# Token selection moved from a stage of its own into the batches of attention, three batches ahead

## The edit

Selection has no stage of its own any more. The first three batches (AHEAD) are chosen in a short prologue, and the batch b+3 is chosen while attention is at batch b, at fixed rows of the body: VectorE takes statistics in row 3, means in row 4 and dot products in row 5; GpSimd computes the scores of the batch (`sel_score`, nine small instructions, the inverse root by a power and one Newton step) between k_again and q_scaled 1; ScalarE spreads them in row 10; TensorE turns them in row 11 into bank 4, which is free between the two halves of the values; VectorE counts in rows 14, 15 and 18 and forms the places in row 18; and GpSimd scatters after hn_make. TensorE must not write bank 4 before the counting has read it, so it waits for `place_ready` at row 19, and the value products of the first half begin at row 19 instead of 18. x comes in a ring of three batches (`xr`), from which the rows are scattered directly; the copy into `x_out` is gone. gamma, beta, w and b come packed in one transfer. In the prologue VectorE clears vp, prob, qh and kT, which GpSimd did; GpSimd does the constants that are needed later after the first batch's queries (`later_consts`); and of the first batch's queries only group 0 is split before row 0, the others in rows 1, 5 and 8. `half` has 128 partitions instead of 88.

```diff
@@ constants, ring, packed weights
-GROUPS = 8
-BG = B // GROUPS
-STAT = BG * TPP
-X_RING = 4
+X_RING = 3
+
+AHEAD = 3
...
+TOK = {"gamma": C, "beta": C, "w": C, "b": 1}
...
-        xe = alloc(sel, "xe", [NP, B * TPP * XW])
...
+        xr = alloc(att, "xr", [NP, X_RING, TPP, XW])
+        tokp = alloc(att, "tokp", [NP, sum(TOK.values())])
...
@@ places in the rows of a batch
-        AV = (18, 4)
-        VALUES_OUT = (22, 7)
+        AV = (19, 4)
+        VALUES_OUT = (23, 7)
+
+        STATS, MEANS, DOTS, WIDE, TURN, RANK = 3, 4, 5, 10, 11, (14, 15, 18)
+
+        FIRST_HALVES = {1: 1, 2: 5, 3: 8}
...
+            own += [(b, g, j) for g, at in FIRST_HALVES.items() for j in range(2) if at + behind == r and this and not prev]
@@ SyncE
-            for g in range(GROUPS):
-                for b in range(g * BG, g * BG + BG):
-                    sp.dma_start(xe4[:, b, :, 0:C], xv[:, b]).then_inc(x_loaded[g], 16)
+
+            def load_rows(s):
+                sp.dma_start(xr[:, s % X_RING, :, 0:C], xv[:, s]).then_inc(x_loaded[s % X_RING], 16)
+
+            load_rows(0)
+            sp.dma_start(tokp[:], tok).then_inc(tok_loaded, 16)
+            load_rows(1)
             sp.dma_start(early[:], early_w).then_inc(w_loaded, 16)
+            load_rows(2)
             sp.dma_start(late[:], late_w).then_inc(w_loaded, 16)
...
-            for s in range(X_RING):
-                sp.wait_ge(scattered[s], 16 * TPP * (B // X_RING))
+            def chosen(s):
+                sp.wait_ge(scattered[s % X_RING], 16 * TPP * (s // X_RING + 1))
+
+            chosen(0)
             load_x(0)
+            load_rows(X_RING)
+            chosen(1)
             sp.wait_ge(hn_ready, 1)
             load_x(1)
+            load_rows(X_RING + 1)
...
                 if nxt2:
+                    chosen(b + 2)
                     sp.wait_ge(hn_ready, b + 2)
                     load_x(b + 2)
+                if b + 2 + X_RING < B:
+                    load_rows(b + 2 + X_RING)
@@ GpSimd
-            with pool.Fori(0, B // X_RING) as i:
-                for s in range(X_RING):
-                    pool.wait_ge(place_ready, X_RING * i + s + 1)
...
+            for s in range(AHEAD):
+                sel_score(s)
+            scatter(0)
...
+            scatter(1)
...
             pool.sem_inc(prep_ready, 1)
+            scatter(2)
...
+                if b + AHEAD < B:
+                    sel_score(b + AHEAD)
+                if nxt:
                     q_scaled(b + 1, 1)
...
+                if b + AHEAD < B:
+                    scatter(b + AHEAD)
                 if prev:
+                    if b == 1:
+                        pool.wait_ge(ids_zeroed, 16 * (BLANKS + 2))
                     send_ids(b - 1)
 
             hn_make(0)
-            hn_make(1)
-            pool.wait_ge(ids_zeroed, 16 * (BLANKS + 2))
             pool.wait_ge(w_loaded, 32)
             pool.wait_ge(qs_ready, 1)
-            for g in range(NG):
+            q_scaled(0, 0)
+            k_again(0, 0)
+            q_scaled(0, 1)
+            hn_make(1)
+            for g in range(2, NG):
                 q_scaled(0, g)
-                if g == 0:
-                    k_again(0, 0)
+            later_consts()
@@ ScalarE
+            def wide(s):
+                act.wait_ge(score_ready, s + 1)
+                wait(act, rows_ready, s)
+                nc.scalar.activation(sc_wide[:], score[:, s % X_RING].unsqueeze(2).to_broadcast([NP, TPP, NP]), ACT.Copy).then_inc(wide_ready, 1)
...
+                    if b + AHEAD < B and r == WIDE:
+                        wide(b + AHEAD)
...
-            for g in range(NG):
-                for j in range(2):
-                    q_hi(0, g, j)
+            for j in range(2):
+                q_hi(0, 0, j)
@@ TensorE
+                    if b + AHEAD < B and r == TURN:
+                        wait(pe, oT_ready, 2 * b)
+                        turn_scores(b + AHEAD, VALUES)
+                    if b + AHEAD < B and r == AV[0]:
+                        pe.wait_ge(place_ready, b + AHEAD + 1)
...
@@ VectorE
-            for g in range(GROUPS):
-                dve.wait_ge(x_loaded[g], 16 * BG)
-                stat(g)
...
+            dve.memset(vp[:], 0.0)
+            dve.memset(prob[:], 0.0)
+            dve.memset(qh[CB:CA, 3, :].bitcast(F32), 0.0)
...
+                row, own = bank[at][0:NP, 0:N], score[:, s % X_RING, t:t + 1]
+                rank_c.mark(dve.tensor_scalar(junk[:, 0, :], row, own, 0.0, ALU.is_gt, ALU.add, accum_out=above[:, t:t + 1]))
+                rank_c.mark(dve.scalar_tensor_tensor(out=junk[:, 1, :], in0=row, scalar=own, in1=earlier[:, t, :],
+                                                    op0=ALU.is_equal, op1=ALU.mult, accum_out=equal[:, t:t + 1]))
...
+            for s in range(AHEAD):
+                row_stats(s)
+                row_means(s)
+                row_dots(s)
+            dve.wait_ge(consts_ready, 1)
+            choose(0)
+            dve.wait_ge(w_loaded, 32)
             dve.tensor_scalar(bqk[:, 0:2], bqk[:, 0:2], SCALE, None, ALU.mult).then_inc(bq_ready, 1)
...
             ins.then_inc(w_lo_ready, 1)
+            for s in range(1, AHEAD):
+                choose(s)
```

More of the change, by code:

```diff
@@ L527, in _ @@
                                        pattern=[[-1, 128]], channel_multiplier=1))
+            ch.link(pool.memset(half[:], -0.5))
+            ch.link(pool.memset(earlier[:], 1.0))
+            for t in range(TPP):
+                ch.link(pool.affine_select(out=earlier[:, t, :].rearrange("p (a q) -> p a q", a=TPP),
+                                           in_=earlier[:, t, :].rearrange("p (a q) -> p a q", a=TPP),
+                                           compare_op=ALU.is_gt, fill=0.0, base=t,
+                                           pattern=[[-1, TPP], [-TPP, NP]], channel_multiplier=TPP))
@@ new lines, in scatter @@
+            def scatter(s):
+                wait_apart(pool, place_ready, s + 1, pool_passed)
+                for t in range(TPP):
+                    pool.indirect_dma_start(out=xs, out_offset=bass.IndirectOffsetOnAxis(ap=place[:, s % X_RING, t:t + 1], axis=0),
+                                            in_=xr[:, s % X_RING, t, :], in_offset=None).then_inc(scattered[s % X_RING], 16)
+            for s in range(AHEAD):
+                sel_score(s)
+            scatter(0)
+            ch.link(pool.memset(qs[:], 0.0))
@@ L1243, in _ @@
-            rank(0, True)
-            with dve.Fori(1, B // X_RING) as i:
-                rank(i)
-            find_place(B - 1, X_RING - 1)
-            dve.wait_ge(prep_ready, 1)
-            dve.wait_ge(w_loaded, 32)
+            ch.mark(dve.memset(kT[CB:CA, :].bitcast(F32), 0.0))
+            ch.sync()
+            dve.memset(prob[96:128, :, 0:KEEP], 1.0)
+            for parity in range(2):
+                at = (4 * parity + 3) * KEEP
+                for row in BL_ROWS:
+                    ins = dve.memset(kT[row:row + 1, at:at + KEEP].bitcast(F32), 1.0)
@@ new lines, in row_dots @@
+            def row_dots(s):
+                stat_c.sync()
+                wait(dve, dots_ready, s)
+                for t in range(TPP):
+                    ins = dve.scalar_tensor_tensor(out=parts[:, t, :], in0=xr[:, s % X_RING, t, 0:C], scalar=xr[:, s % X_RING, t, C:C + 1],
+                                                   in1=gw[:], op0=ALU.subtract, op1=ALU.mult, accum_out=dots[:, s % X_RING, t:t + 1])
+                    if t < TPP - 1:
+                        stat_c.mark(ins)
+                ins.then_inc(dots_ready, 1)
+                stat_c.end()
@@ L1252, in hnT_lo, with find_place @@
+            def find_place(s):
+                rank_c.sync(dve_passed)
+                rank_c.end()
+                dve.scalar_tensor_tensor(out=place[:, s % X_RING], in0=above[:], scalar=row0[:, s:s + 1], in1=equal[:],
+                                         op0=ALU.add, op1=ALU.add).then_inc(place_ready, 1)
             def hnT_lo(b):
@@ L1428, in _ @@
             ins.then_inc(w_lo_ready, 1)
+            for s in range(1, AHEAD):
+                choose(s)
+            dve.wait_ge(prep_ready, 2)
             hnT_lo(0)
```

302 lines of the change are left out of this document (128 added, 174 removed).

## What the kernel has to compute

```python
# 1 selection: keep 262 of 375 tokens of each batch, in the order of their scores
xn = (x - mean) * rsqrt(var + 1e-5) * gamma + beta
scores = einsum('bnd,d->bn', xn, w) + b
_, idx = top_k(scores, 262)
h = take_along_axis(x, idx)
# 2 talking-heads attention, 12 heads of 16
q, k, v = split(layernorm(h) @ w_qkv + b_qkv)
a = softmax(mix(q @ k.T * 16**-0.5, w_l) + b_l)
h = h + (mix(a, w_w) + b_w) @ v @ w_proj + b_proj
# 3 mixture of 8 experts, the best 2 of each token
h = h + sum over the 2 experts of weight * (silu(n @ Wg.T) * (n @ Wu.T)) @ Wd.T   # n = layernorm(h)
```

## Where the time went without the edit

| | us |
|---|---|
| three runs, median (lowest to highest) | 2889.11 (2888.63 to 2890.48) |
| the profiled execution | 2890.45 |
| its span in the trace | 2888.7 |
| PE / PEld / DVE / ACT / POOL busy, share of the span | 87% / 79% / 52% / 58% / 56% |

### Its profile

One profiled execution on the slowest core, in us unless ns is written; L12 is line 12 of the kernel. 1 busy time (PEld: TensorE's weight loads), 2 busy tenths in 40 slices (PEclk: granted clock), 3 DMA queues, 4 the chain that ended last, 5 costly groups with the idle time before them and its releaser, 6 DMA issues.

```text
span 2888.7 us, 70385 instructions
## 1 busy us (share of the span) xinstructions
PE 2498.8 (87%) x21633; PEld 2271.9 (79%) x21634; DVE 1493.1 (52%) x5132; ACT 1677.9 (58%) x4940; POOL 1611.5 (56%) x1788
## 2 busy tenths in 40 slices
PE   0121799999999999999999999983999999999998
PEld 0011799898998889989898988982888888888887
DVE  6873656566565655656566565645333333333332
ACT  0121778778787777877778787764333333333333
POOL 1377456666666666666666666642444444444444
PEclk9999999999999999999999999995999999999999
DMA  3221000000010000000000000016222222222222
GB/s 104 82 66 47 9 17 21 17 23 17 17 23 14 23 17 18 23 15 22 17 22 19 17 21 17 21 42 225 38 36 38 35 36 37 36 37 35 38 35 31
DMA packets 124243, 101.69 MB, mean 35 GB/s; under 512 B 48387, under 2 KB 113136, under 8 KB 123872
## 3 DMA queue, kind: packets, MB, share of 16 engines
q0 software_dynamic: 42032, 41.71, 8.8%
q1 hardware_dynamic: 81968, 56.83, 7.0%
HBM read 59.15 MB, written 39.05 MB: 34 GB/s over the span
## 4 chain that ended last, share of the span: by engine, by line
PE 71%; ACT 11%; issue 6%; POOL 4%; SPq 3%; DVE 2%; DMA 2%; ACTq 0%; POOLq 0%; DVEq 0%
PE bank L1118 17%; PE bank L992 13%; PE bank L981 13%; PE bank L1134 9%; PE bank L1006 5%; ACT prob L810 4%; PE bank L959 3%; PE bank L1016 3%; PE bank L1127 3%; SPq L438 3%; POOL xs L579 3%; ACT wz L816 2%; ACT pT L824 2%; PE bank L968 1%; ACT qh L805 1%
## 5 line engine op out<-in xcount | busy, mean ns | idle before, releaser
L981 PE MATMUL bank<-kT,qh 128*120 128x262 f32 x4320 | 733.7, 300 | 15.2 <-DVE qh L1263 7.7
L992 PE MATMUL bank<-wz,prob 121*88 121x120 f32 x5184 | 678.7, 266 | 36.3 <-ACT wz L816 28.7
L992 PEld LDWEIGHTS bank<-wz,prob 121*88 121x88 f32 x5184 | 584.7, 156 | 69.2 <-ACT wz L816 69.2
L1287 DVE TENSOR_REDUCE nmax<-bank 120x1 f32<-120x262 f32 x864 | 367.9, 426 | 458.9 <-PE bank L981 447.5
L981 PEld LDWEIGHTS bank<-kT,qh 128*120 128x120 f32 x4320 | 570.3, 184 | 41.9 <-issue 41.7
L824 ACT ACTIVATE pT<-bank 88x360 f32<-88x360 f32 (+1 forms) x864 | 402.2, 466 | 304.5 <-PE bank L992 302.3
L618 POOL TENSOR_TENSOR q_full<-qs,late 128x840 f32<-128x840 f32 (+1 forms) x256 | 403.2, 1596 | 190.0 <-DVE qh L1263 161.2
L1118 PE MATMUL bank<-wgu,x_hi 128*128 x1242 | 464.6, 428 | 1.5 <-DVE x_lo L1483 1.4
L899 ACT ACTIVATE sg<-bank 128x256 f32<-128x256 f32 x414 | 159.2, 384 | 522.0 <-PE bank L1118 522.0
L810 ACT ACTIVATE prob<-bank,nmax 120x262 f32<-120x262 f32 x864 | 406.2, 470 | 6.0 <-DVE nmax L1287 5.8
L719 POOL DMA_INDIRECT out<-yo,to_row x138 | 220.9, 1601 | 334.0 <-DVE yo L1496 308.9
(11 more groups left out here) (180 smaller groups left out, 3478.5 us busy)
## 6 DMA issues: line engine op xcount, KB each, us to landing
xe<-x SPq DMA_DIRECT2D x32, 281.2 KB
wgu<-WgT SPq DMA_DIRECT2D x8, 768.0 KB, 12.8
wgu<-WuT SPq DMA_DIRECT2D x8, 768.0 KB, 14.1
wd<-WdT SPq DMA_DIRECT2D x1, 4608.0 KB, 28.7
x_in<-xs SPq DMA_DIRECT2D x32, 133.4 KB
x_res<-xs SPq DMA_DIRECT2D x32, 132.0 KB
out<-hres SPq DMA_DIRECT2D x32, 132.0 KB
n_rows<-n SPq DMA_DIRECT2D x32, 132.0 KB
```

The source lines that it names most:

```text
L981: ins = pe.matmul(score_bank(r)[0:ROWS, 0:KEEP], qh[:, q, ROWS * r:ROWS * r + ROWS], kT[:, (4 * odd + k) * KEEP:(4 * odd + k + 1) * KEEP], ...
L992: ins = pe.matmul(turned_bank(b, r)[0:TILE, H * n * t:H * n * (t + 1)].rearrange("p (h q) -> p h q", h=H), prob[0:ROWS + 1, (b * RT + r) % ...
L1287: dve.tensor_reduce(nmax[0:ROWS, r:r + 1], score_bank(r)[0:ROWS, 0:KEEP], AX.X, ALU.max, negate=True).then_inc(max_done, 1)
```

## Forecast, written ahead of the run

Selection was taken as paid in full ahead of attention, and attention as bound by TensorE. From 2890.45, minus 229.0 (prologue) and 4.2 (first batch), plus 29 x 1.1 and 3 x 0.35, gives 2690 us; range 2660 to 2745.

## On the chip

The kernel now needs 5.6% less time.

| | before | changed |
|---|---|---|
| runs shown beside each other, median (lowest to highest) | 2889.80 (2888.63 to 2894.28) | 2729.39 (2725.06 to 2732.32) |
| the profiled execution, and its span | 2890.45, 2888.7 | 2730.56, 2728.8 |
| ratio, 95% interval | | 0.9441, 0.9424 to 0.9458 |
| end of the first `hn_make` (E) | 279.2 | 53.2 |
| third batch's rows turned, after the first batch's | 76.7 | 85.6 |

The time lies inside the range, but outside the 2668 to 2712 that the forecast had as its own, in the part that a rival had been given.

The account below looks back on a forecast made before the run.

Parts of the forecast that it names:

- E: Prologue: the end of the first hn_make moves from 279.2 to 50.2, 229 us earlier.
- the first batch: First attention batch: exponential 9.4 us earlier, less 5.2 for six query halves in rows 1, 5 and 8: 4.2 gained.
- An ordinary batch: Each of 29 choosing batches costs 1.1 us more; neighbouring projections lie about 52.2 us apart.
- The turn: Row 11: the transposes take TensorE about 0.4 us, pushed into row 15's wait of 0.43, so free.
- The place: Row 18: VectorE ends counts and places at 1059.4, TensorE is ready at 1059.35: 0.15 us lost a batch.
- The two counts: Rows 14 and 15: counts ahead of the row maxima make ScalarE 0.4 us late; TensorE loses 0.3 in row 15.
- The router's 0.7: Row 18: n2T is copied later, and TensorE, without value products there, loses 0.7 us before the router.
- The dots: Row 5: beside q_scaled 0, one stretch of 1.6 us, at most 0.2 a batch, 6 us; not in the sum.
- counts on the path: Rival: four counts of rows 14 and 15 reach TensorE, 2.6 us a batch, 2734; chance 0.25 with longer prologue.
- longer prologue: Variant told with that rival: prologue 15 to 25 us longer, E at 65 to 75, nearly the same time; shared chance 0.25.
- Hidden: Rival: ranking costs attention nothing, as TensorE has waits to fill: 2657 us; chance 0.15.
- GpSimd becomes the bound: Rival: GpSimd's scatter instructions are slow, at 8 us each 27.5 added a batch, 2930 us in all; chance 0.03.

Follow-up runs that it names:

- e4: Changed kernel with e3's rows and, on GpSimd, the score of the batch three ahead in front of q_scaled 0 and k_again: 2722.14 us.
- e5: Changed kernel with e3's dots, e4's order, spread in row 7, turn in 8, counts in 8, 10, 11, value products back in row 18: 2689.88 us.
- e6: e5 with the third batch's scatter behind the first hn_make instead of ahead of it: 2685.43 us.
- e9: Changed kernel with e10's counts, e3's dots, e4's order, e6's scatter and the value products back in row 18: 2671.09 us.
- e7: Kernel before plus three unread transposes of a constant in row 11 of each batch but the first, behind that row's mix: 2889.27 us.
- e1: Kernel before with only the first half's value products one row later (from row 19, copied out in row 23), nothing chosen in attention: 2921.79 us.
- e2: Changed kernel without the six counts of each later batch, the rest of the selection and the moved value products kept: 2713.78 us.
- e3: Changed kernel with statistics, means and dots in rows 1, 2 and 3 instead of 3, 4 and 5: 2721.02 us.
- e10: Changed kernel with the third count and the place in row 16 instead of row 18, nothing else moved: 2720.52 us.

## Looking back

### Why the forecast was 39 us short

The mechanism held: selection left the path, and attention paid a part back. The step that failed is the first batch, mis-sized by 12 us; half clock was no term at all. The terms of the sum, against the profiled execution:

- **E: 53.2 instead of 50.2, +3.0.** The chain of VectorE was right within 1.2 us, with other reasons: x was there sooner, and the memsets (10.2 us in sum) stand ahead of the statistics instead of being hidden behind the load. The Trainium skill's one cycle an element ("VectorE: DVE Perf Modes", Zero memsets can be issued as uint32) had given an estimate of 11.8; the largest here, 3240 elements in 2.76 us, is faster than that, and the measurement decides. Undersized was what GpSimd does between two scatters: the second begins at 37.4 instead of 34.4 and the third at 44.3 instead of 40.4, while `hn_make` is 0.7 shorter.
- **The first batch: +12.** Forecast 76.7 - 4.2 + 1.1 = 73.6 from the first to the third transposes, measured 85.6. This is the term that failed. Its gain came: the first exponential ran

```profile
76.94 0.48 ACT L829 ACTIVATE prob<-bank,nmax 120x262 f32<-120x262 f32 x1 [6.15 <-DVE nmax L1297]
```

  23.6 us after the first transposes instead of 32.5, 8.9 of the forecast's 9.4. What came back behind it was mis-sized: from there to the third transposes it is 62.0 us instead of 44.2, 17.8 more, where the forecast had 5.2 for ScalarE's halves and 1.1. The price of the same edit on GpSimd was not worked out: its ring waits for those halves, and `sel_score` stands behind it (5 us, e4). `later_consts`, named for a late spread, is not the cause: it ends at 90.0, and the ring waits 5.50 more. The place wait of 2.49 and half clock behind it are the next part, not parted by a run: with both cures (e5, e6, e9) the stretch is 76.2 to 76.6, as long as before. A net gain of 4.2 was seen in no run.
- **An ordinary batch: 52.4, forecast 52.2.** The sum was nearly right, the terms are not all as told. The turn is free (e7), but through row 14, not row 15. The place is 0.19 in the mean (forecast 0.15). The two counts delay ScalarE as described, by 0.24 us in this row of ScalarE,

```profile
861.75 0.48 ACT L829 ACTIVATE prob<-bank,nmax 120x262 f32<-120x262 f32 x1 [0.24 <-DVE nmax L1297]
```

  and it shows as 0.36 in row 18, not as 0.3 in row 15. The router's 0.7 is nearly the 0.72 of e1, yet that is the move of the value products by itself, which the prediction had at 0.35. That the terms still add up to nearly the forecast is in part luck.
- **The dots: 7.7 us, forecast at most 6, and 0 in the sum.** The Trainium skill's rule ("SBUF — State Buffer", Who interferes with whom) spoke against the sum, and the trace agrees with both halves of it: the dots, with two SBUF inputs, are stretched beside q_scaled, and the counts, with one at most, never took more than 0.61 us. Mis-sized was the length: the prediction took one wait of 1.6 us, about one of the two instructions of q_scaled 0, while a dot that meets both loses 3.6, and only then is the projection late.
- **Half clock: 12.2 us, not in the prediction.** Six of the 28 batches are longer by 1.2 to 2.8 us, five of them in rows 19 and 20. In the batch from 685.9 the granted clock is 0.57 of full speed between 707.9 and 714.2, and a group of value products takes 1.63 us there and 0.92 behind it:

```profile
708.00 1.63 PE L1026 MATMUL bank<-pT,vp 88*32 88x140 f32 x24
...
714.97 0.92 PE L1026 MATMUL bank<-pT,vp 88*32 88x140 f32 x24
```

  Just ahead TensorE had waited for `n2T`, as in every batch.

These give 3.0 + 12 + 7.7 + 12.2, and 28 batches that are 0.25 longer without them, 7: 42, against 2730.56 - 2690 = 40.6. The rival "counts on the path" named nearly the measured time, but that is luck: its 2.6 a batch for counts and bank was 0.5 to 0.6 in truth (e2, without the falls), and its longer prologue did not come. "Hidden" is refuted by e1 and e2, "GpSimd becomes the bound" by its 39 us of 52.6.

What stays open is what brings the clock down. After the first batch, falls in rows 19 and 20 were in the profiles of the changed kernel, e3, e4 and e10, that is with the counts and the late value products together; with one of the two alone (e1, e2; e5, e6, e9) there was none, only the 1.5 us in rows 3 and 4 that the kernel before has too. How many come differs between e3 and e4 though rows 9 to 21 have the same order, and one execution of each was profiled. Which of the waits is needed was not tried.

### What to carry to other kernels

Ask of each instruction that is moved what it covered where it stood: the value products filled the wait for `n2T`, and taking them out cost 0.72 us a batch with no instruction added. When work is put off to later rows, follow each ring that then waits for it, on every engine, and see what is queued behind that wait. A VectorE instruction with two inputs from SBUF belongs where GpSimd is only issuing transfers, as in e3, and not just ahead of GpSimd's long reads.

### What the runs showed of the hardware

- A VectorE instruction of 0.41 us that began half a us before a pair of GpSimd instructions that read SBUF lasted 3.99, until both were done; GpSimd's pair took 3.24, as without it. In each of the 28 batches a dot was stretched so, and it ended 0.2 us behind the pair. By the starts in the trace, a dot of 0.41 us that began half a us ahead would have been over before the pair began, so how the two meet is not shown. In e3, beside GpSimd's issue of id stores, the median is 0.41; its longest, 1.56, is in the first batch, where the dots again meet a q_scaled.
- A wait of 0.3 us between two groups of matmuls (row 14) stood in no row of the timeline as idle; the distance between neighbouring groups showed it.
- A VectorE memset took 0.85 ns an element of a partition (3240 in 2.76 us).
